# Cross attention of a decoder layer: scores on half arrays, paired maxima, one reciprocal for both halves of the heads

## What was changed

The eight heads of a half are laid out as two times four: partitions 0 to 63 hold four heads, 64 to 127 the other four, and the keys are block diagonal over four heads only (308 columns). A chunk of scores is 104 keys, three chunks for a half of the heads; each of its four steps is two products, on the upper and on the lower 64 partitions, into two neighbouring PSUM banks, and one exponential reads both banks. The maxima are eight pairs of products with one reduction of 616 columns each, over two pairs of banks, and the negative maximum is kept as one fp16 number in place of two. The denominators of both halves are summed into one bank by a mask that puts the second half in other rows; one reciprocal at the end of the group covers both, a selector product spreads it over the 128 rows for each half, and the numerators, which ScalarE copies out of PSUM, are multiplied with it in the next group's body. The values of the next batch are masked on GpSimd in place of DVE, part of the indicator comes by a DMA, and the loop over the batches in TensorE's program is written out. The diff, cut to its core:

```diff
-NCH = -(-GK // P)
-LAST = GK - (NCH - 1) * P
+QH4 = HG // 2
+QK = QH4 * KEYS
+CH = 104
+NCH = -(-QK // CH)
+LAST = QK - (NCH - 1) * CH
...
-        KCUR = sb("KCUR", [P, 2, DC, 2, HG, KEYS], F16)
+        KCUR = sb("KCUR", [P, 2, DC, 2, QH4, KEYS], F16)
+        MD = sb("MD", [P, NCH, 2, 2, 2 * HD], F32)
+        SEL = sb("SEL", [P, 2, P], F32)
+        REC = sb("REC", [P, GTOK], F32)
...
+        def middle(g, m, c):
+            return (m, c) == (0, 1) and not (isinstance(g, int) and g == GROUPS - 1)
+
+        def score_banks(g, m, c):
+            return [MXB[:, 0], MXB[:, 1]] if middle(g, m, c) else SC
+
+        def score_pair(g, m, c):
+            return MXP[:, :] if middle(g, m, c) else SCP[:, :]
+
+        MXQ = [MXP, WKP]
...
-                            KRAW[:, v, m, ds(b, 1), :].broadcast_to([P, HG, KEYS]),
-                            MK[:, :].unsqueeze(2).broadcast_to([P, HG, KEYS]), ALU.mult)
+                            KRAW[:, v, m, ds(b, 1), :].broadcast_to([P, QH4, KEYS]),
+                            MQ[:, :].unsqueeze(2).broadcast_to([P, QH4, KEYS]), ALU.mult)
...
+            def vcur(b):
+
+                pool.wait_ge(s["v_in"], (b + 1) * (64 * DC)).then_inc(s["pool_past"], 1)
+                pool.wait_ge(s["pv_mm"], b * 4).then_inc(s["pool_past"], 1)
+                for m in range(DC):
+                    for c in range(NCH):
+                        rows = CH if c < NCH - 1 else LAST
+                        ins = pool.tensor_tensor(
+                            VCUR[0:rows, m, c].rearrange("p r v (a e) -> p r (v a) e", a=2),
+                            VFLAT[0:rows, m, c].unsqueeze(2).broadcast_to([rows, 2, 4, HD]),
+                            MV[0:rows, c].rearrange("p v a -> p (v a)").unsqueeze(1).unsqueeze(3)
+                            .broadcast_to([rows, 2, 4, HD]),
+                            ALU.mult)
+                ins.then_inc(s["vcur_r"], 1)
...
             def exps(g, m, c, first=False):
-                rows = P if c < NCH - 1 else LAST
+                rows = CH if c < NCH - 1 else LAST
                 act.wait_ge(s["sc_mm"], g * (2 * NCH) + (m * NCH + c + 1))
                 if c == 0 and not first:
                     act.wait_ge(s["pv_mm"], 2 * g + m)
-                act.activation(PB[0:rows, c, :], SC[(m * NCH + c) % 2][0:rows, :], ACT.Exp)\
+                act.activation(PB[0:rows, c].rearrange("p r t -> p (r t)"), score_pair(g, m, c)[0:rows, :], ACT.Exp)\
                     .then_inc(s["exp_r"], 1)
+
+            def numerator(g, m):
+                act.wait_ge(s["pv_mm"], 2 * g + (m + 1))
+                act.activation(AT[:, m], NUM[:, :], ACT.Copy).then_inc(s["nc_r"], 1)
...
-                for u in range(16):
-                    j, m, half = u // 4, u // 2 % 2, u % 2
+                for u in range(8):
+                    j, m = u // 2, u % 2
                     if u == 0:
                         pe.wait_ge(s["qh_r"], 2 * g + 2)
                         pe.wait_ge(s["kcur_r"], b + 1)
-                    if not (isinstance(g, int) and g == 0 and u < 2):
-                        pe.wait_ge(s["mx_r"], 16 * g + (u - 1))
-                    pe.matmul(MXB[:, half, 0:GK // 2], QH[:, par, m, j * P:(j + 1) * P],
-                              KCUR[:, ds(bp, 1), m, 0, 4 * half:4 * half + 4].rearrange("p a h k -> p (a h k)"),
-                              start=True, stop=True).then_inc(s["mx_mm"], 1)
+                    if u == 1:
+                        pe.wait_ge(s["ql_r"], 2 * g + 2)
+                    if u >= 2:
+                        pe.wait_ge(s["mx_r"], 8 * g + (u - 1))
+                    for half in range(2):
+                        a, z = half * (P // 2), (half + 1) * (P // 2)
+                        mm = pe.matmul(MXQ[u % 2][:, half * 512:half * 512 + QK], QH[a:z, par, m, j * P:(j + 1) * P],
+                                       KCUR[a:z, bp, m, 0].rearrange("p h k -> p (h k)"), start=True, stop=True)
+                    mm.then_inc(s["mx_mm"], 1)
                     yield
...
             def s1_mt(g):
                 pe.wait_ge(s["mh_r"], g + 1)
                 for j in range(GT):
-                    mm = pe.transpose(MTP[j // 2][:, j % 2 * P:(j % 2 + 1) * P], MH[:, j, :], ID16[:, :])
+                    mm = pe.transpose(MTP[j // 2][:, j % 2 * P:(j % 2 + 1) * P],
+                                      MH[:, j].rearrange("p a h -> p (a h)"), ID16[:, :])
                 mm.then_inc(s["mt_mm"], 1)
 
             def s2_scores(g, par, bp, m, c, units=iter(())):
                 if m == 0 and c == 0:
                     pe.wait_ge(s["mT_r"], g + 1)
                     pe.wait_ge(s["ql_r"], 2 * g + 2)
-                rows = P if c < NCH - 1 else LAST
-                if not (isinstance(g, int) and g == 0 and m == 0 and c < 2):
-                    pe.wait_ge(s["exp_r"], g * (2 * NCH) + (m * NCH + c - 1))
-                o = SC[(m * NCH + c) % 2][0:rows, :]
-                kk = KCUR[:, ds(bp, 1), m].rearrange("p a v h k -> p (a v) (h k)")
-                kh, kl = kk[:, 0, c * P:c * P + rows], kk[:, 1, c * P:c * P + rows]
-                ind = IND[:, m * GK + c * P:m * GK + c * P + rows]
-                pe.matmul(o, ind, MT[:, :], start=True, stop=False)
-                next(units, None)
-                pe.matmul(o, kh, QL[:, par, m], start=False, stop=False)
-                next(units, None)
-                pe.matmul(o, kl, QH[:, par, m], start=False, stop=False)
-                next(units, None)
-                pe.matmul(o, kh, QH[:, par, m], start=False, stop=True).then_inc(s["sc_mm"], 1)
-                next(units, None)
+                rows = CH if c < NCH - 1 else LAST
+                if m == 0 and c and g == GROUPS - 1:
+                    pe.wait_ge(s["exp_r"], g * (2 * NCH) + c)
+                elif (m, c) == (0, 2):
+                    pe.wait_ge(s["exp_r"], g * (2 * NCH) + 1)
+                elif m == 1 and c:
+                    pe.wait_ge(s["exp_r"], g * (2 * NCH) + NCH + c)
+                banks = score_banks(g, m, c)
+                kk = KCUR[:, bp, m].rearrange("p v h k -> p v (h k)")
+                half = [slice(0, P // 2), slice(P // 2, P)]
+                at = slice(c * CH, c * CH + rows)
+                for r, h in enumerate(half):
+                    i0 = m * QK + c * CH
+                    pe.matmul(banks[r][0:rows, :], IND[h, i0:i0 + rows], MT[h, :], start=True, stop=False)
+                for r, h in enumerate(half):
+                    pe.matmul(banks[r][0:rows, :], kk[h, 0, at], QL[h, par, m], start=False, stop=False)
+                for r, h in enumerate(half):
+                    pe.matmul(banks[r][0:rows, :], kk[h, 1, at], QH[h, par, m], start=False, stop=False)
+                for r, h in enumerate(half):
+                    mm = pe.matmul(banks[r][0:rows, :], kk[h, 0, at], QH[h, par, m], start=False, stop=True)
+                mm.then_inc(s["sc_mm"], 1)
...
             def s2_pv(g, b, m, units=iter(())):
                 pe.wait_ge(s["exp_r"], g * (2 * NCH) + (m + 1) * NCH)
                 if m == 0:
                     pe.wait_ge(s["vcur_r"], b + 1)
-                if not (isinstance(g, int) and g == 0 and m == 0):
-                    pe.wait_ge(s["at_r"], 2 * g + m)
-
-                for o, w in ((NUM, VCUR[:, m]), (DEN, MV)):
+                    if g:
+                        pe.wait_ge(s["at_r"], 2 * g)
+                else:
+                    pe.wait_ge(s["nc_r"], 2 * g + 1)
+
+                for o in (NUM, DEN):
                     for v in range(2):
                         for j in range(4):
-                            rows = P if j + v < NCH - 1 else LAST
-                            mm = pe.matmul(o[32 * j:32 * j + 32, :],
-                                           w[0:rows, j + v, v].rearrange("p a e -> p (a e)"),
-                                           PB[0:rows, j + v, :], start=(v == 0), stop=(v == 1))
+                            r, c = j // 2, j % 2 + v
+                            rows = CH if c < NCH - 1 else LAST
+                            w = VCUR[0:rows, m, c, r, v] if o is NUM else MD[0:rows, c, v, m]
+                            mm = pe.matmul(o[32 * j:32 * j + 32, :], w, PB[0:rows, c, r, :],
+                                           start=(v == 0 and (o is NUM or m == 0)),
+                                           stop=(v == 1 and (o is NUM or m == DC - 1)))
                         if (o, v) != (DEN, 1):
                             next(units, None)
                 mm.then_inc(s["pv_mm"], 1)
                 for _ in units:
                     pass
+
+            def s2_spread(g):
+                pe.wait_ge(s["rec_s"], g + 1)
+                pe.wait_ge(s["nc_r"], 2 * g + 2)
+                for m, o in enumerate((NUM, DEN)):
+                    pe.matmul(o[:, :], SEL[:, m], REC[:, :], start=True, stop=True).then_inc(s["rb_mm"], 1)
...
+                    if out:
+                        s2_spread(g - 1)
```

(50 more changed lines are left out.)

## The computation

```python
def _L0_xattn_ref(q, k, v, wq, bq, wk, bk, wv, bv, wo, bo):
    ...
    qh = (q @ wq.T + bq).reshape(B, Nq, NUM_HEADS, HEAD_DIM).transpose(0, 2, 1, 3)
    kh = (k @ wk.T + bk).reshape(B, Nk, NUM_HEADS, HEAD_DIM).transpose(0, 2, 1, 3)
    vh = (v @ wv.T + bv).reshape(B, Nk, NUM_HEADS, HEAD_DIM).transpose(0, 2, 1, 3)
    attn = jnp.einsum('bhqd,bhkd->bhqk', qh * SCALE, kh)
    attn = jax.nn.softmax(attn, axis=-1)
    out = jnp.einsum('bhqk,bhkd->bhqd', attn, vh)
    out = out.transpose(0, 2, 1, 3).reshape(B, Nq, C)
    return out @ wo.T + bo
...
x = x + _L0_attn_ref(_layernorm(x, axis=-1), ...)
x = x + _L0_xattn_ref(_layernorm(x, axis=-1), ctx_1024, ctx_1024, ...)
x = x + _L0_ffn_ref(_layernorm(x, axis=-1), ...)
```

## The kernel as it stood

| | before |
|---|---|
| median of three runs | 729.66 us |
| the profiled execution | 725.83 us, span 724.1 us |
| TensorE matmul busy | 593.2 us (82%) |
| TensorE weight load busy | 304.9 us (42%) |
| DVE busy | 491.6 us (68%) |
| ScalarE busy | 325.9 us (45%) |
| GpSimd busy | 351.3 us (49%) |

### Profiler output for the unedited kernel

The page is one execution under the profiler, slowest core; times in us unless marked ns, Lnnn a source line. Parts: engine busy times, 40 slices in busy tenths (PEclk is TensorE's granted clock), DMA queues, the critical chain, the costliest instruction groups (busy, mean ns, idle before and its releaser), DMA issues.

```text
span 724.1 us, 13078 instructions
## 1 busy us (share of the span) xinstructions
PE 593.2 (82%) x3152; PEld 304.9 (42%) x3153; DVE 491.6 (68%) x1416; ACT 325.9 (45%) x739; POOL 351.3 (49%) x437
## 2 busy tenths in 40 slices
PE   1896879699898888979799969897669999999910
PEld 0675435233334342525243515563335555555510
DVE  4677437846568575756758656875767777777696
ACT  3853734456565654646556322432223333333331
POOL 5765550716545766467647442534543333333353
PEclk9998989579999998989989979999999999999965
DMA  9902000066000001010101012344654433333397
GB/s 315 308 6 22 0 1 1 1 219 220 1 6 30 31 23 37 4 58 0 58 1 60 8 51 51 76 90 95 159 149 111 89 79 76 84 86 92 86 383 283
DMA packets 93229, 62.49 MB, mean 86 GB/s; under 512 B 68186, under 2 KB 78558, under 8 KB 93056
## 3 DMA queue, kind: packets, MB, share of 16 engines
q1 hardware_dynamic: 85168, 44.04, 22.7%
q0 software_dynamic: 6864, 16.86, 6.9%
q10 hardware_dynamic: 1152, 1.06, 0.5%
HBM read 27.97 MB, written 25.56 MB: 74 GB/s over the span
## 4 chain that ended last, share of the span: by engine, by line
PE 44%; DVE 16%; SPq 10%; issue 10%; ACT 7%; DMA 5%; POOL 3%; another core or an unknown queue 3%; ACTq 0%; DVEq 0%; POOLq 0%
SPq L391 5%; PE bank L1089 4%; PE bank L916 4%; PE bank L1047 4%; PE bank L1069 3%; PE bank L1071 3%; PE bank L1106 2%; PE bank L905 2%; PE bank L1075 2%; DVE X L1820 2%; PE bank L1073 2%; SPq L387 2%; SPq L392 2%; PE bank L1229 2%
## 5 line engine op out<-in xcount | busy, mean ns | idle before, releaser
L616 POOL DMA_INDIRECT y_rows<-AR,CST x79 | 78.4, 992 | 148.8 <-ACT AR L851 133.3
L514 POOL TENSOR_TENSOR W<-STG,W 128x512 f16<-128x512 f32 (+1 forms) x48 | 55.7, 1161 | 94.4 <-ACT W L657 93.2
L840 ACT ACTIVATE AR<-AR 128x256 f32<-128x256 f32 x79 | 32.9, 417 | 148.5 <-DVE AR L1728 121.5
L575 POOL DMA_INDIRECT xs_rows<-AR,SLOT x64 | 63.2, 988 | 34.4 <-issue 18.2
L754 ACT ACTIVATE AR<-bank 128x512 f32<-128x512 f32 (+1 forms) x80 | 47.5, 595 | 66.4 <-PE bank L1075 47.6
L1496 DVE RECIPROCAL AR<-bank 128x512 f32<-128x512 f32 x16 | 53.7, 3354 | 30.6 <-PE bank L1089 28.8
L1482 DVE TENSOR_REDUCE MX<-bank 128x4 f32<-128x308 f32 x128 | 56.5, 474 | 20.1 <-PE bank L1047 13.1
L1227 PE MATMUL bank<-W,KCUR 128*128 x158 | 60.9, 385 | 0.0
L1226 PE MATMUL bank<-W,KCUR 128*128 x158 | 60.8, 385 | 0.0
L1047 PE MATMUL bank<-KCUR,AR 128*128 (+1 forms) x128 | 43.2, 342 | 21.4 <-DVE MX L1482 9.8
L1744 DVE TENSOR_TENSOR AR<-bank,AR 128x256 f16<-128x256 f32 x79 | 33.5, 425 | 35.9 <-ACT AR L844 32.0
(11 more groups left out here) (241 smaller groups left out, 1431.1 us busy)
## 6 DMA issues: line engine op xcount, KB each, us to landing
W<-in_wexp SPq DMA_DIRECT2D x16, 768.0 KB, 5.6
W<-y_rows SPq DMA_DIRECT2D x8, 1024.0 KB, 13.1
X<-in_x SPq DMA_DIRECT2D x4, 1024.0 KB, 11.8
out<-X SPq DMA_DIRECT2D x8, 512.0 KB, 8.0
CST<-in_cst SPq DMA_DIRECT2D x1, 1309.0 KB, 8.3
KCUR<-xs_rows SPq DMA_TRANSPOSE x79
CST<-xs_rows SPq DMA_DIRECT2D x79, 1.0 KB
y_rows<-AR,CST POOLq DMA_INDIRECT x79
```

The lines of the kernel that those rows point to most:

```text
L514: pool.tensor_tensor(w[:, 1], STG[:, q], w[:, 0], ALU.subtract).then_inc(s["w_split"], 1)
L575: pool.indirect_dma_start(xs_rows, bass.IndirectOffsetOnAxis(ap=SLOT[:, par, k, j:j + 1], axis=0), RB[:, par, j, :], None, bounds_check=XS ...
L616: pool.indirect_dma_start(y_rows, bass.IndirectOffsetOnAxis(ap=NIX[:, k:k + 1], axis=0), CY[:, k, :], None, bounds_check=TOPK * NTOK - 1, ...
```

## Expected

TensorE was taken to end each group of 37.63 us, busy 32.40; terms -4.3, -1, -3.5, +1.85 and +2.5 gave -4.5 us a group, times seven, -31 us: 698 us, range 684 to 716.

## Timing with the edit

The kernel now needs 3.2% less time.

The changed kernel takes 706.23 us (median of ten runs, 699.63 to 707.65); the kernel before, in the same runs, 727.78 us. The ratio is 0.9678, with a 95% interval from 0.9644 to 0.9713: 21.5 us faster, inside the range, where 31 us had been summed. Every ratio here is to the kernel before on the same chip in the same runs; disturbed executions are left out of it, so that it can differ a little from that of two medians. By the ratio the gain is 3.2%, or 23 us.

What follows compares the result with a forecast made beforehand.

Steps and rivals of the forecast that it cites:

- the score products of a group use two halves of the array side by side: Scores on TensorE: ten chunks of about 1.07 us become six at the same cost, -4.3 us a group.
- 3.5 us a group of TensorE's waits go: TensorE's waits for DVE: one reciprocal at the group's end and eight reductions for sixteen remove 3.5 us a group.
- 2.5 us of new waits: Exponentials over pairs of banks: the second half's later two chunks each wait for one, +2.5 us a group.
- The reciprocal: On DVE, 3.36 us twice a group, the first ahead of the query's residue; one at the end helps remove waits.
- The maxima: Sixteen products become eight pairs, about -1 us a group; eight reductions of 616 replace sixteen of 308.
- The added terms: Costs added in each group: +1.85 us for the spread and +2.5 us for waits on exponentials over two banks.
- The spread: Two fp32 products of 512 columns on TensorE, added in each group: +1.85 us.
- the exponential over two banks: Exponentials over pairs of banks: about 1.0 us each, estimated from 0.596 us for one bank.
- -4.5 us a group, times seven, and nothing else moves: Whole sum: -4.5 us in each of seven full groups, -31 us, with the expert stage not touched.
- The expert stage is not touched: Stage of expert tiles: the change leaves it as it was, so no term was given for it.

## Review

### Why the prediction was right, and where its sum was not

- *The time falls, because the score products of a group use two halves of the array side by side: right, and it is the main cause.* Before, a group's scores were ten chunks of 1.07 us; after, six chunks of 0.86 to 0.90, in which every slot of 0.215 us holds two products. Summed over a group that is 10.7 us against 5.4; the prediction took 1.07 for the new chunk too, and so had -4.3 us where -5.3 was to be had. That this time makes the gain is shown by the changed kernel with two of the four steps of each chunk put back on all 128 partitions: its chunks took 1.83 us, 11.0 us a group, and with the paired maxima and the one reciprocal still in place the ratio to the kernel before went from 0.968 to 0.994. Of the 0.97 us more a chunk 0.43 are the steps that no longer go side by side; the rest is passages between steps of 64 and of 128 partitions.
- *3.5 us a group of TensorE's waits go, through one reciprocal ahead of the query's residue and eight reductions less: the step that was wrong.* With the 2.5 us of new waits that the prediction added, TensorE's pauses should have shrunk by 1 us a group. In the seven stretches between query projections they grew, from 33.3 to 37.2 us, and the whole gain there is busy time (230.15 to 195.79 us). In one group at a granted clock of 1.00 before and after (37.6 us and 34.1 us long) the pauses are 5.2 us before and 5.8 after, of which 2.2 are the new waits for exponentials: 1.7 us of old waits went, not 3.5. The longest of the old ones, 2.32 us, was read as a wait for DVE's maximum, but DVE and ScalarE stood idle through it as well, and a like standstill is in the changed kernel.
  - The reciprocal: with one after each half put back, and the spread product and the copies taken out, the kernel took 709.49 us, ratio 0.9765: 0.9% dearer than the change. TensorE's pauses in the seven stretches were 6.6 us more, under 1 us a group. The long reciprocal (3.36 us) stands largely under the query projection, which keeps TensorE busy 3.7 us. The rest of that kernel's loss is work at a lower clock, whose cause is open.
  - The maxima: under-sized as a condition. With sixteen single maxima put back, behind the chunks, the kernel took 752.1 us, ratio 1.024, slower than before the change; with the sixteen products between the steps of the scores it was 773.7 us, beside 733.47 of the kernel before, and the granted clock of six groups was 0.76 to 0.81. From the end of the query projection to the numerators of the second half TensorE has 6.8 us in the changed kernel where it had 12.8, so that waits for sixteen reductions of 0.475 us show. A gain of the pairing by itself is not shown; it lets the gain of the scores through.
- *The added terms were about right.* The spread, the product that lays the one reciprocal out over the 128 rows, took 1.82 us a group (1.85 summed), the exponential over two banks 1.04 us (1.0), the reduction over 616 columns 0.793 us. The waits of the second half's chunks for their exponential were 0.32 and 0.86 us in the same group, and 1.05 us stood before the numerators, 2.2 us against 2.5.
- *-4.5 us a group, times seven, and nothing else moves: the first half held by errors that cancel and by luck with the clock, the second failed.* The seven stretches between query projections are 30.5 us shorter (263.47 to 232.99), 4.4 a group. But two whole groups with the same granted clock before and after are only 3.5 and 3.4 us shorter; three whose clock was higher after are 5.7 to 7.1 us shorter. The prediction had no term for the clock, and that the change raises it is not shown: over the whole span it is 0.919 after and 0.925 before. And 11 us came back outside of the stretches: 4.9 us from the last query projection to the first expert tile, 2.8 us from there to the end, and 3.3 us at the start.
  - "The expert stage is not touched" was wrong. The last group's spread has moved between its first two tiles, with 1.02 us of waiting for the reciprocal in front of it; from the first tile to the output projection it is 6.0 us in place of 4.1. With the two reciprocals put back, that stage took 283.6 us in place of 288.75.
  - In the last group there is no next group whose maxima fill TensorE's waits, and every chunk there waits for the one before to leave the only pair of banks; two such pauses were 1.12 us each, the spread waited 1.28 us for the reciprocal, and the granted clock of the stretch is 0.79 where it was 0.90. How the 4.9 us divide among these was not tried; putting the two reciprocals back took 1.5 us of them away.
  - The 3.3 us at the start, up to the first query projection, go with the clock: some products there ran at the lower of the two clock levels where they ran at the higher before (four fp32 products in 1.86 us in place of 1.03). The five variants of the changed kernel reached that point after 122.2 to 123.5 us, against 124.7 here and 121.35 in the kernel before, so at least 1.2 us of the 3.3 belong to this execution and not to the change.

### What to carry to other kernels

Where a product uses only half of the rows with anything but zeros, lay two such products on the upper and the lower 64 partitions, into two banks: a slot then does the work of two. Look next at what the shortened stretch used to hide, here the reductions on DVE, and shorten that in the same step, or the gain turns into waits and a lower clock, as the 752.1 us with single maxima show. Before a wait is put on the engine that a profile names, look whether that engine was idle too. Count the last group and the seam to the next stage by themselves; a sum per group misses what is put there.

### What the runs showed of the hardware

- Two matmuls on the upper and lower 64 partitions start together even when three other products of the upper half stand between them in the kernel's text: with all four of the upper half ahead of the lower half's, a chunk of eight products took 0.91 us, as with neighbours paired. The Trainium skill (TensorE: Matmul & The Clock Gate, section Measured speedup vs the span model) gives a measured speedup of 3.07 for four products of 32 rows side by side; the trace here agrees in kind, with two products of 64 rows in one slot of 0.215 us.
- A passage between steps that use 64 and 128 partitions costs about 0.13 us each way (0.35 for a pair on halves ahead of a full one, where 0.215 stands among its like).
- Pauses of 1.85 to 2.9 us on TensorE, with shorter ones before them, were followed by products at the lower clock level in several variants: eight fp32 products took 1.94 in place of 1.07 us. A pause alone does not decide it: behind 2.13 us in the changed kernel's group at 290.02 and 2.32 us in the kernel before the clock stayed at 1.00. Which variant loses this way decides several us: another order of the same products left each product's time as it was and cost 6 us, with a clock of 0.91 in three groups instead of one.
- In most groups, before and after the change, TensorE, ScalarE and DVE stand idle together once: 1.8 us in the group at 226.99 before, 1.3 us in the one at 253.66 after, from the recorded end of products to the start of what waits for them. The profile puts TensorE's wait behind it down to DVE or to issue; what it comes from is open.
